# Audio tower on one core: x loaded in halves, the first two pairs' x issued around the weights, and a new order of work on every engine

### What does this kernel compute?

```python
h = _L0_tok_ref(x, w, b, gamma, beta, alpha)
#   y = depthwise conv over time, 5 taps, stride 2, + b
#   yn = (y - mean(y)) * rsqrt(var(y) + 1e-3) * gamma + beta, per batch
#   where(yn > 0, yn, alpha * yn)
h = h + _L0_attn_ref(_layernorm(h), W_qkv, b_qkv, W_out, b_out)
#   q2, k2 = squares of the centred q and k, each over its sum, then l2-normalized
#   (v + q2 @ (k2^T @ v) / sqrt(N)) @ W_out + b_out
h = h + _L0_ffn_ref(_layernorm(h), router and expert weights)
#   router: relu layer, logits of 6 experts, softmax, top 2, softmax of the two
#   experts: 64 -> 64 -> 64 -> 64, relu after the first two layers
return h
```

### What was edited?

x of a pair is loaded in two halves of the rows (four transfers instead of two), each half with its own semaphore, and TensorE waits for each half ahead of its transposes. Pair 0's x is issued ahead of the weights, and pair 1's right behind them, ahead of the transfer that waits for the set-up's bias. The order is new on TensorE, ScalarE, VectorE and GpSimd: the first layer of the experts is all done in step s+2, with the second layer of expert group 0; groups 1 and 2 of the second layer open step s+3; the gated products of groups 1 and 2 mostly go to step s+4; the transposes of the output and the residual add go to step s+5; the statistics of the first layernorm go to the start of the next step; the centring product stands ahead of the attention product. In step 0 the copy of the folded value weights on VectorE stands ahead of the taps of the convolution. The operations and their shapes are the same. Below is the core of the diff.

```diff
-        x_ready = [sem(f"x_ready{i}") for i in range(2)]
+        x_ready = [[sem(f"x_ready{i}_{part}") for part in range(2)] for i in range(2)]
...
+            def load(pair, slot):
+                for part in range(2):
+                    for b in range(2):
+                        j = slice(part * NX // 2, (part + 1) * NX // 2)
+                        sp.dma_start(
+                            x_in[:, slot, j, b, :],
+                            x[bass.ds(2 * pair + b, 1)].rearrange("o (p j) c -> p (o j) c", j=NX)[:, j, :]
+                        ).then_inc(x_ready[slot][part], 16)
+
+            load(0, 0)
+            for dst, src in weight_loads:
+                sp.dma_start(dst, src).then_inc(s_w, 16)
+            load(1, 1)
+
...
-                    for b in range(2):
-                        sp.dma_start(x_in[:, slot, :, b, :],
-                                     x[bass.ds(2 * (p0) + b, 1)].rearrange("o (p j) c -> p (o j) c", j=NX)
-                                     ).then_inc(x_ready[slot], 16)
+                    if late(p0):
+                        load(p0, slot)
+                if begun:
+                    sp.wait_ge(SET.sem, SET.at("low_bias", 0))
+                    sp.dma_start(kv_bias[1:2, :, :], kv_lo[:, :, :]).then_inc(s_b, 16)
...
-                if begun:
-                    for dst, src in weight_loads:
-                        sp.dma_start(dst, src).then_inc(s_w, 16)
-
-                    sp.wait_ge(SET.sem, SET.at("low_bias", 0))
-                    sp.dma_start(kv_bias[1:2, :, :], kv_lo[:, :, :]).then_inc(s_b, 16)
...
-                if on3:
-                    if worked(p3 - 1):
-                        pe.wait_ge(EXPERT2_RELU_21.sem, EXPERT2_RELU_21.at(p3 - 1))
-                    nc.tensor.matmul(bh[1][:, 0:T], stack_hi[:, E0 + 1 * 128:E0 + 2 * 128],
-                                     l2[:, 1 - slot, 1 * NT:2 * NT, :], start=True, stop=False)
...
-                if on0:
-                    pe.wait_ge(x_ready[slot], loaded(p0, slot))
+                if on0:
+                    pe.wait_ge(x_ready[slot][0], loaded(p0, slot))
                     if worked(p0 - 1):
                         pe.wait_ge(MOVED1.sem, MOVED1.at(p0 - 1))
                     for j in range(NX // 2):
...
                     i.then_inc(X_TURNED0.sem, 1)
+                if on4:
+                    if worked(p4):
+                        pe.wait_ge(GATED_00.sem, GATED_00.at(p4))
+                    nc.tensor.matmul(bk[0][:, 0:T], pick[:, 2, :], gateT[:, slot, 0 * NT:1 * NT, :],
+                                     start=True, stop=True).then_inc(GATES_SPREAD_20.sem, 1)
+                if on5:
+                    pe.wait_ge(THIRD_COPIED.sem, THIRD_COPIED.at(p5))
+                    if worked(p5 + 3):
+                        pe.wait_ge(ATT_SCALED.sem, ATT_SCALED.at(p5 + 3))
+                    for j in range(NT):
+                        i = nc.tensor.transpose(bt[0:TP, j * 128:(j + 1) * 128], e_out[:, 1 - slot, j, :], ident)
+                    i.then_inc(OUT_TURNED.sem, 1)
...
+                        pe.wait_ge(EXPERT2_RELU_00.sem, EXPERT2_RELU_00.at(p3))
+                    nc.tensor.matmul(bh[0][:, 0:T], w2[:, 1, :], e1[:, 1 - slot, 1, 0 * NT:1 * NT, :],
+                                     start=True, stop=True).then_inc(EXPERT2_PRODUCT_10.sem, 1)
+
+                    nc.tensor.matmul(bh[1][:, 0:T], w2[:, 1, :], e1[:, 1 - slot, 1, 1 * NT:2 * NT, :],
+                                     start=True, stop=True).then_inc(EXPERT2_PRODUCT_11.sem, 1)
+                if on0:
+                    pe.wait_ge(x_ready[slot][1], loaded(p0, slot))
...
+                if on2:
+                    if worked(p2):
+                        pe.wait_ge(EXPERT1_RELU_01.sem, EXPERT1_RELU_01.at(p2))
+                    nc.tensor.matmul(bh[1][:, 0:T], stack_hi[:, E0 + 1 * 128:E0 + 2 * 128],
+                                     l2[:, slot, 1 * NT:2 * NT, :], start=True, stop=False)
...
-                if on1:
-                    pe.wait_ge(KV_NORMED.sem, KV_NORMED.at(p1))
-                    if worked(p1 - 3):
-                        pe.wait_ge(RESIDUAL_ADDED.sem, RESIDUAL_ADDED.at(p1 - 3))
-                    for j in range(NT):
-                        i = nc.tensor.matmul(bt[0:TP, 2 * j * VW:2 * (j + 1) * VW], q2[:, 1 - slot, j, :], kvn[:, 1 - slot, :],
-                                             start=True, stop=True, skip_group_check=True)
-                    i.then_inc(ATTENDED.sem, 1)
                 if on0:
                     pe.wait_ge(PRELU.sem, PRELU.at(p0))
                     for j in range(NT):
                         i = nc.tensor.matmul(bx[0:TP, j * 130:(j + 1) * 130], h[:, slot, j, :], centre_f[:, :],
                                              start=True, stop=True)
                     i.then_inc(CENTRED1.sem, 1)
+                if on1:
+                    pe.wait_ge(KV_NORMED.sem, KV_NORMED.at(p1))
+                    for j in range(NT):
+                        i = nc.tensor.matmul(bt[0:TP, 2 * j * VW:2 * (j + 1) * VW], q2[:, 1 - slot, j, :], kvn[:, 1 - slot, :],
+                                             start=True, stop=True, skip_group_check=True)
+                    i.then_inc(ATTENDED.sem, 1)
                 if on3:
                     if worked(p3):
                         pe.wait_ge(GATED_01.sem, GATED_01.at(p3))
-                    nc.tensor.matmul(bk[1][:, 0:T], pick[:, 1, :], gateT[:, 1 - slot, 1 * NT:2 * NT, :],
-                                     start=True, stop=True).then_inc(GATES_SPREAD_11.sem, 1)
+                    nc.tensor.matmul(bk[1][:, 0:T], pick[:, 2, :], gateT[:, 1 - slot, 1 * NT:2 * NT, :],
...
+                if on1:
+                    act.wait_ge(CENTRED1.sem, CENTRED1.at(p1))
+                    nc.scalar.activation(
+                        sq1[:, 1 - slot, :].rearrange("p (j c) -> p j c", j=NT),
+                        bx[0:TP, 0:NT * 130].rearrange("p (j c) -> p j c", j=NT)[:, :, 0:128], ACT.Square).then_inc(SQUARED1.sem, 1)
+                if on3:
+                    act.wait_ge(EXPERT2_PRODUCT_01.sem, EXPERT2_PRODUCT_01.at(p3))
+                    nc.scalar.activation(e2[:, 1 - slot, 0, 1 * NT:2 * NT, :], bh[1][:, 0:T].rearrange(
+                        "p (j t) -> p j t", j=NT), ACT.Relu, bias=b2[:, 0:1])
+                if on1:
+                    nc.scalar.activation(hc[:, 1 - slot, :], bx[0:TP, 0:NT * 130], ACT.Copy).then_inc(MOVED1.sem, 1)
+                if on3:
...
+                if on1:
+                    dve.wait_ge(SQUARED1.sem, SQUARED1.at(p1))
+                    V.tensor_reduce(ln1[:, 1 - slot, 0, :], sq1[:, 1 - slot, :].rearrange("p (g c) -> p g c", g=G), AX, ALU.add).then_inc(SUM1.sem, 1)
+                if on4:
+                    dve.wait_ge(GATES_SPREAD_21.sem, GATES_SPREAD_21.at(p4))
+                    dve.wait_ge(EXPERT2_RELU_21.sem, EXPERT2_RELU_21.at(p4))
+                    V.tensor_tensor(e2g[:, slot, 2, 1 * NT:2 * NT, :], e2[:, slot, 2, 1 * NT:2 * NT, :],
+                                    bk[1][:, 0:T].rearrange("p (j t) -> p j t", j=NT), ALU.mult).then_inc(GATED_21.sem, 1)
+                if on1:
+                    dve.wait_ge(SUM1.sem, SUM1.at(p1))
+                    V.tensor_scalar(ln1[:, 1 - slot, 1, :], ln1[:, 1 - slot, 0, :], 1.0 / C, EPS_LAYER, ALU.mult, ALU.add).then_inc(VAR1.sem, 1)
+                if on3:
...
+                if begun:
+                    dve.wait_ge(SET.sem, SET.at("vw", 0))
+                    V.tensor_copy(stack[:, V0:V0 + C], bh[0][:, 0:C])
+                    V.tensor_copy(kv_row[:, C:2 * C], bh[1][0:1, 0:C]).then_inc(SET.sem, 1)
...
-                if begun:
-                    dve.wait_ge(SET.sem, SET.at("vw", 0))
-                    V.tensor_copy(stack[:, V0:V0 + C], bh[0][:, 0:C])
-                    V.tensor_copy(kv_row[:, C:2 * C], bh[1][0:1, 0:C]).then_inc(SET.sem, 1)
```

More of the change, by code:

```diff
@@ L345, in worked, with late @@
             return not isinstance(pair, int) or 0 <= pair < PAIRS
+        def late(pair):
+            return not isinstance(pair, int) or pair >= 2
         def opening(pair):
@@ L493, in step @@
[L493 to L500, removed]
-                                                 e2g[:, slot, j, b * NT:(b + 1) * NT, :], start=False, stop=j == J - 1)
-                    i.then_inc(THIRD_PRODUCT.sem, 1)
+                        pe.wait_ge(EXPERT2_RELU_00.sem, EXPERT2_RELU_00.at(p3))
@@ L515, in step @@
                     nc.tensor.matmul(bh[1][0:1, 0:C], bv, wout, start=True, stop=True).then_inc(SET.sem, 1)
+                if on4:
+                    if worked(p4):
+                        pe.wait_ge(GATED_20.sem, GATED_20.at(p4))
+                    nc.tensor.matmul(bk[0][:, 0:T], pick[:, 1, :], gateT[:, slot, 0 * NT:1 * NT, :],
+                                     start=True, stop=True).then_inc(GATES_SPREAD_10.sem, 1)
+                if begun:
+                    pe.wait_ge(SET.sem, SET.at("vwc", 0))
```

(143 more changed lines are left out.)

513 lines of the change are left out of this document (181 added, 332 removed).

### Where does the old version spend its time?

The page is one execution under the profiler, slowest core; times in us unless marked ns, Lnnn a source line. Parts: engine busy times, 40 slices in busy tenths (PEclk is TensorE's granted clock), DMA queues, the critical chain, the costliest instruction groups (busy, mean ns, idle before and its releaser), DMA issues.

```text
span 368.6 us, 6856 instructions
## 1 busy us (share of the span) xinstructions
PE 320.3 (87%) x2232; PEld 209.5 (57%) x2232; DVE 266.3 (72%) x1020; ACT 265.2 (72%) x586; POOL 168.2 (46%) x181
## 2 busy tenths in 40 slices
PE   0426737899999999999999999999999999999993
PEld 0314626575756566666667575757575757564541
DVE  6553446478787878787878787879797978857651
ACT  2325256678888888879797979888888888776650
POOL 0040553637373737464655546463737373735000
PEclk9999668689999999999999999999999999999999
DMA  4113010010020101111010102020202000000001
GB/s 104 38 43 81 1 39 4 7 38 0 2 51 14 47 19 36 29 34 31 23 39 20 43 13 49 5 57 0 63 0 63 0 21 0 21 0 23 15 9 43
DMA packets 29718, 10.35 MB, mean 28 GB/s; under 512 B 24972, under 2 KB 29700, under 8 KB 29700
## 3 DMA queue, kind: packets, MB, share of 16 engines
q1 hardware_dynamic: 29556, 10.12, 11.1%
q10 hardware_dynamic: 144, 0.01, 0.0%
HBM read 7.05 MB, written 3.07 MB: 27 GB/s over the span
## 4 chain that ended last, share of the span: by engine, by line
PE 76%; ACT 11%; DVE 4%; DMA 3%; POOL 2%; issue 2%; SPq 1%; DVEq 0%; ACTq 0%; POOLq 0%
PE bt L500 8%; PE bt L694 4%; PE bs L677 4%; PE bh L630 3%; PE bh L533 3%; DMA x_in<-x_dram 3%; PE bx L700 3%; PE bs L661 3%; PE bh L644 3%; PE bh L519 3%; ACT kvn L845 3%; PE bs L614 3%; PE bl L542 2%; PE bx L507 2%; ACT sq L859 2%
## 5 line engine op out<-in xcount | busy, mean ns | idle before, releaser
L404 POOL TENSOR_TENSOR at<-at,minus_half 125x6 f32<-125x6 f32 x16 | 21.1, 1321 | 82.3 <-DVE at L1022 82.3
L500 PE MATMUL bt<-e2g,w 128*64 128x375 f32 x192 | 32.9, 478 | 0.0
L944 DVE COPY l<-bl 128x750 f16<-128x750 f16 x16 | 8.8, 551 | 25.4 <-PE bl L526 25.4
L427 POOL TENSOR_TENSOR ln<-ln,minus_half 125x6 f32<-125x6 f32 x16 | 21.4, 1340 | 10.0 <-DVE ln L1147 10.0
L390 POOL TENSOR_TENSOR hl<-t,hl 125x384 f16<-125x384 f32 x16 | 14.6, 915 | 19.6 <-ACT hl L752 19.6
L859 ACT ACTIVATE sq<-bx 125x384 f32<-125x384 f32 x16 | 7.8, 490 | 20.1 <-PE bx L700 20.1
L430 POOL TENSOR_TENSOR ln<-ln,minus_half 125x6 f32<-125x6 f32 x16 | 21.3, 1330 | 1.4 <-DVE ln L1167 1.4
L737 ACT ACTIVATE xT<-bx 128x375 f32<-128x375 f32 x16 | 13.7, 853 | 9.5 <-PE bx L475 9.3
L770 ACT ACTIVATE l<-bl 128x750 f16<-128x750 f16 x16 | 12.7, 794 | 10.7 <-PE bl L542 10.7
L420 POOL TENSOR_TENSOR hvb<-hv,b_wide 125x384 f32<-125x384 f32 x16 | 19.7, 1233 | 1.3
L475 PE MATMUL bx<-const_in,x_in 125*128 125x125 f32 x48 | 8.9, 300 | 13.1 <-DMA x_in<-x_dram 12.0
(11 more groups left out here) (259 smaller groups left out, 1180.8 us busy)
## 6 DMA issues: line engine op xcount, KB each, us to landing
x_in<-x_dram SPq DMA_DIRECT2D x32, 187.5 KB
out_dram<-y_out SPq DMA_DIRECT2D x32, 93.8 KB
const_in<-squares_const SPq DMA_DIRECT2D x1, 192.0 KB, 2.4
stack<-stack_dram SPq DMA_DIRECT2D x1, 192.0 KB
w<-w_dram SPq DMA_DIRECT2D x1, 192.0 KB
stack<-stack_dram SPq DMA_DIRECT2D x1, 96.0 KB
w<-w_dram SPq DMA_DIRECT2D x1, 96.0 KB
head<-head_dram SPq DMA_DIRECT2D x1, 48.2 KB
```

The lines of the kernel that those rows point to most:

```text
L404: nc.gpsimd.tensor_tensor(at[:, 1, :], at[:, 0, :], minus_half[0:TP, :], ALU.pow)
L427: nc.gpsimd.tensor_tensor(ln1[:, slot, 2, :], ln1[:, slot, 1, :], minus_half[0:TP, :], ALU.pow).then_inc(RSTD1.sem, 1)
L500: i = nc.tensor.matmul(bt[b * C:(b + 1) * C, 0:T], w3[:, j, :], e2g[:, slot, j, b * NT:(b + 1) * NT, :], start=False, stop=j == J - 1)
```

### How long did it take before?

| | us |
|---|---|
| time, median of 3 runs | 371.21 (370.27 to 372.13) |
| the profiled execution | 370.46 |
| its span in the trace | 368.6 |
| TensorE (PE) busy | 320.3 (87%) |
| VectorE (DVE) busy | 266.3 (72%) |
| ScalarE (ACT) busy | 265.2 (72%) |
| GpSimd (POOL) busy | 168.2 (46%) |

### What happened to the run time?

The kernel now needs 2.4% more time.

The changed kernel took 380.86 us (median of 4 runs, 379.3 to 381.12) against 371.67 us for the kernel before beside it. The ratio is 1.0239, with a 95% interval of 1.0192 to 1.0287: slower by 2.4%. The profiled execution has a span of 378.9 us, 10.3 us more than before.

What follows compares the result with a forecast made beforehand. The prediction took TensorE to bound the repeated steps and latency the opening. Its terms summed as 371.2 - 4 (loop) - 1 (opening) - 1.5 (experts' first layer earlier) + 1.5 (drain) = 366.2 us, range 358 to 374.

Steps and rivals of the forecast that it cites:

- Step 1 of the forecast: In the loop's repeated steps: part of the waits of TensorE's weight loads goes, minus 4 us.
- the three largest waits of TensorE's weight loads: In the loop: 8.3 us for the scaled key-value tile, 7.4 for l1's low half, 6.8 for an expert's relu.
- the quarter that I counted of the three waits: In the loop: of about 22 us of waits a quarter counted as gain, most lying under the previous product's tail.
- Step 2: Opening: x of pair 1 there early, pair 0 delayed, minus 1 us; experts' first layer a step earlier, minus 1.5 us.
- The delay of 2 us: In the opening: the folded value weights' copy, now ahead of the first tap, delays pair 0 by about 2 us.
- Step 3: In the drain: a longer gating chain costs plus 1.5 us.
- The way to the other side that I named: Bx wait and tighter relu chains cost 0.4 us in each of 12 steps, pair 0 2 us late: 378 us; slower: 0.22.

### Why was the prediction wrong?

The forecast was 366.2 us with a range of 358 to 374; the kernel took 380.86 us, against 371.67 us before it. The direction was wrong. The sum had minus 4 us for the loop, minus 2.5 for an earlier x and the experts moved forward, and plus 1.5 for the drain; the traces show plus 12.7 in the 11 loop steps from pair 4 to pair 15, minus 4.4 ahead of them and plus 2.0 behind them.

**The main cause.** In the changed kernel GpSimd, which works in order, copies the residual into y_out ahead of the low half of l1. The copy must wait for the store that leaves its half of y_out, and the change had moved the residual add and that store into the copy's own step. Four halved x transfers issued 1 us behind the store kept the copy until 4.1 to 4.3 us after the store's issue in every other step, and TensorE then stood for 2.09 us at the transposes of l1. With the two GpSimd blocks swapped and nothing else, the kernel took 362.34 us: 18.5 us less than the changed kernel. With the copy in its place but x issued only after the store had landed it took 363.99 us; with x in two whole transfers, 364.7 us. In the kernel before, where the store is a step older and x is whole, the copy at the same place gave 372.02 us against 371.57. So the copy's place alone does not make the loss, and taking away either the place or the halved x right behind the store removes it. That the store in the copy's own step is needed as well is read from the trace: with the older store the copy starts 8.3 us behind the store's issue and finds it landed. No run changed that alone.

**How 0.8 us became 1.4 or 3 us a step.** In every other step of the loop the copy comes 0.8 us later (4.25 us behind the store, not 3.48), and it and the low half then run beside VectorE's convolution taps. In one such step the copy took 0.73 us instead of 0.50, the low half 1.21 instead of 0.91, and a tap 1.14 instead of 0.61. The low half thus ended 0.8 + 0.2 + 0.3 = 1.3 us later than in the steps between, and two of the long steps are 1.4 us longer than those. The other three, 3.0 us longer, hold a fall of TensorE's clock to its lower level, 1.2 GHz, right after the 2.09 us wait: the granted clock was 0.66 from 212 to 217 us, and 0.50 from 213 to 216 us. The clock's part is thus about 1.6 us in each of these three (22.2 against 20.6 us), some 5 us of the 12.7 that the eleven steps lost against before.

**Step 1 of the forecast, the loop gains 4 us: this is the step that failed.** I took the three largest waits of TensorE's weight loads and asked which of them the new order covers. The waits I named did go: at the attention product 8.3 us became 2.3, and the relu's wait vanished. But I read only TensorE's and VectorE's new order and did not follow GpSimd's, where moving one small copy put a transfer's landing in front of the producer of the second largest wait in my own list, the low half of l1. I had put the low half's wait at nothing worse than before, and it cost TensorE 15.3 us. Without that wait the loop's term would have been right in kind and close in size: with the blocks swapped the mean step was 18.72 us against 19.09, which is 4.1 us in 11 steps. The closeness is partly luck, as the quarter that I counted of the three waits came from no row.

**Step 2, the opening gains 1 us by x and 1.5 us by the experts moved forward: right in kind, too small.** Pair 4 was reached 4.4 us earlier (101.38 against 105.80). With the new loading of x alone in the kernel before, it was reached 2.1 us earlier, and the kernel took 368.15 us beside 371.57. The other 2.3 us came with the new order; no run tells how much of it is the experts' part. Some of it is also how the clock fell: the kernel with x held back until the store had landed has the same program up to there, and reached pair 4 at 100.10 us. The delay of 2 us that I put against it, for the weights' copy ahead of the first tap, was there: with x alone the first tap began at 10.65 us, in the changed kernel at 13.26, 2.6 us later, and pair 0's centring product at 23.14 us, not 21.56. I took the 14.43 us at which the copy ran before for the time when it could run; it stood behind three taps there, and its products had ended at 13.40 us (12.89 in the changed kernel). What I had at nothing is what the halves do for pair 0: its first transposes begin at 5.52 us instead of 8.16, which hides most of the delay. Its x was the first load behind a table of constants in the kernel before too, so only the halves are new for it.

**Step 3, the drain loses 1.5 us: near in size by luck.** It lost 2.0 us, but 1.7 of them lie in one group: the last output products took 3.75 us, with the granted clock at 0.50 from 370 to 373 us, and 2.06 us before.

```profile
369.71 3.75 PE L522 MATMUL bt<-e2g,w 128*64 128x375 f32 x12
```

The kernel before:

```profile
361.04 2.06 PE L500 MATMUL bt<-e2g,w 128*64 128x375 f32 x12
```

In the kernels with the blocks swapped, with x held back and with x whole, the same products took 2.06 us, and the stretch from pair 15 to the end took 52.9 to 53.0 us, against 52.8 in the kernel before. So the new order cost the drain 0.1 to 0.2 us, and the longer gating chain does not show as a loss of 1.5 us.

**The way to the other side that I named was another one.** I named the wait for bx at the next x and tighter relu chains, 0.4 us a step. In the changed kernel's list of waits of TensorE between 90 and 320 us there is one line only, the low half of l1. The weight loads for x wait 3.0 us for a copy of x out of bx in 10 steps, which is 0.3 us a step and does not show as idle TensorE.

**What stays open.** Four halved transfers behind the store hold it up and two whole ones do not, at the same distance of 1 us, and four halved ones 1.4 to 1.5 us behind it hardly do (3.5 us to the copy). How the transfers share the queue to bring that about was not measured; the trace does not tell the packets of a store from those of x. Also open is why the same 2.09 us wait was followed by a lower clock at 212, 253 and 295 us and not at 132 and 172 us.

### What carries over to other kernels?

When the order of the work is drawn up anew, follow each engine that works in order, the lightly loaded ones too: an instruction that waits for a transfer holds up everything behind it, and here a copy that is needed two steps later stood ahead of work needed at once, on an engine 45% busy, and putting it behind that work took the kernel from 380.86 to 362.34 us. Put a wait for a transfer behind all that is urgent, and count the distance in steps from a buffer's store to its reuse: here a store issued in the same step was a latency of 3.3 us or more. A load that nobody needs soon, issued right behind a store that somebody waits for, is worth holding back: that alone gave 363.99 us.

### What did the runs show of the hardware?

- A store of two transfers of 93.8 KB, from its issue to the instruction that waited for it: 3.3 to 3.4 us with no load right behind it, 3.39 to 3.48 us with two whole x transfers 1.0 to 1.3 us behind it, and 4.1 to 4.3 us with four halved ones begun 1.0 us behind it (3.9 us once, at 1.06 us), but 3.5 us where those began 1.4 to 1.5 us behind it. The Trainium skill, DMA: Bandwidth & Descriptors, section "Queues, rings and completion order", says that a completion's semaphore write on a DMA engine lands only after every earlier write of that engine, across its queues. No run here shows that writes of x were ahead of the store's semaphore write, or separates that from plain sharing of the engines.
- VectorE and GpSimd hold each other up. VectorE's 125x36 operation on two SBUF inputs took 796 ns on the mean in the changed kernel's loop, against 234 ns before; in one step it began at 128.43 us, 0.2 us into GpSimd's 0.95 us subtraction, and ended with it:

```profile
128.43 0.80 DVE L997 TENSOR_TENSOR rt<-rt 125x36 f32<-125x36 f32 x1
```

  The Trainium skill, SBUF — State Buffer, section "SBUF: two separate sides", says that a VectorE operation with two SBUF inputs and a GpSimd operation that reads SBUF take their shared port pair as an exclusive lock for the whole instruction. This trace agrees. VectorE's busy time rose by 22.7 us (266.3 to 289.0) for the same 1,020 instructions, and that does not make the loss: with 289.4 us of it the kernel with the swapped blocks took 362.34 us.
- Stalls of about 2 us in a loop that is otherwise full can cost twice: in three of five such steps the clock then fell, and the step took 22.2 us instead of 20.5 to 20.6.
